# Graph attention on one core: the last band's sums in four banks, its last steps pair by pair of tiles

## The edit

The last band uses four PSUM banks (3 to 6) of two tiles each. Its first 60 steps are multiplied as before, eight tiles to a step. The mean row is then added with four matmuls of 260 columns, and the last four steps, whose weights fill the four slots, are multiplied pair by pair of tiles: all four steps for tiles 0 and 1, then for tiles 2 and 3, and so on. After each pair VectorE takes reciprocals and normalises, ScalarE takes the exponential, VectorE forms max(h, 0) + x beside it and min(exp, 1) - 1 behind it and adds the two. SyncE stores the first three pairs (four DMAs of 32 KB each), SyncE and ScalarE the fourth (two each).

```diff
@@ -122,6 +122,7 @@
 
         ps = ctx.enter_context(nc.psum_tensor("ps", [P, 8, 512], F32))
         acc = [ps[:, 3 * k:3 * k + 3, 0:BANK_TILES * FE].rearrange("p b (t f) -> p b t f", f=FE) for k in range(2)]
+        last_acc = ps[:, 3:7, 0:2 * FE].rearrange("p b (t f) -> p b t f", f=FE)
         zps = [ps[:, 1:3, :], ps[:, 5:7, :]]
 
         def xt_bank(g):
@@ -156,7 +157,8 @@
         weights_ready, weights_used = sem("weights_ready"), sem("weights_used")
         rden_ready, sums_taken = sem("rden_ready"), sem("sums_taken")
         elu_chain, out_ready = sem("elu_chain"), sem("out_ready")
-        last_sums, last_exp, last_chain, last_ready = sem("last_sums"), sem("last_exp"), sem("last_chain"), sem("last_ready")
+        pair_done, last_rden, last_sums, last_exp, last_chain, last_ready = (
+            sem("pair_done"), sem("last_rden"), sem("last_sums"), sem("last_exp"), sem("last_chain"), sem("last_ready"))
 
         g_diag, g_spread = sem("g_diag"), sem("g_spread")
         g_adj, g_adj_free = sem("g_adj"), sem("g_adj_free")
@@ -205,6 +207,12 @@
         def safe(eng):
             eng.wait_ge(flag_ready, 1)
             return eng.value_load(flag[0:1, 0:1], min_val=0, max_val=1) == 1
+
+        def store_pair(eng, pair, groups):
+            for group in groups:
+                part = slice(group * SQ, (group + 1) * SQ)
+                rows = out_runs[group][:, BANDS - 1, pair // 2, pair % 2 * 2 * F:(pair % 2 + 1) * 2 * F]
+                eng.dma_start(rows, obuf[part, pair * 2 * F:(pair + 1) * 2 * F]).then_inc(out_done, 16)
 
         block = ctx.enter_context(nc.Block())
 
@@ -253,13 +261,10 @@
                         band_of_loads(pair * 2 + half, half)
                 band_of_loads(BANDS - 2, 0)
                 band_of_loads(BANDS - 1, 1, rows=False)
-                for h in range(2):
-                    sp.wait_ge(last_ready, h + 1)
-                    for group in (0, 1):
-                        part = slice(group * SQ, (group + 1) * SQ)
-                        sp.dma_start(out_runs[group][:, BANDS - 1, h, :], obuf[part, h * UNIT:(h + 1) * UNIT])\
-                            .then_inc(out_done, 16)
-                sp.wait_ge(out_done, (BANDS - 1) * 64 + 128)
+                for pair in range(4):
+                    sp.wait_ge(last_ready, pair + 1)
+                    store_pair(sp, pair, range(4) if pair < 3 else (0, 1))
+                sp.wait_ge(out_done, (BANDS - 1) * 64 + 256)
 
             def general_path():
                 for k in range(EARLY + 1 + RAW_SLOTS // 2, CHUNKS):
@@ -572,16 +577,13 @@
                 band_of_gates(BANDS - 2, 0)
                 band_of_gates(BANDS - 1, 1, last=True)
 
-                for h in range(2):
-                    act.wait_ge(last_sums, h + 1)
-                    columns = slice(h * UNIT, (h + 1) * UNIT)
+                act.wait_ge(out_ready, BANDS - 1)
+                for pair in range(4):
+                    act.wait_ge(last_sums, pair + 1)
+                    columns = slice(pair * 2 * F, (pair + 1) * 2 * F)
                     nc.scalar.activation(ebuf[:, columns], hbuf[:, columns], ACT.Exp).then_inc(last_exp, 1)
-                for h in range(2):
-                    act.wait_ge(last_ready, h + 1)
-                    for group in (2, 3):
-                        part = slice(group * SQ, (group + 1) * SQ)
-                        act.dma_start(out_runs[group][:, BANDS - 1, h, :], obuf[part, h * UNIT:(h + 1) * UNIT])\
-                            .then_inc(out_done, 16)
+                act.wait_ge(last_ready, 4)
+                store_pair(act, 3, (2, 3))
 
             def general_path():
                 load_unit(act, 0, 3, (2, 3))
@@ -873,27 +875,25 @@
                             steps(band, half, pair)
 
                 def last_band(band):
-                    half = band % 2
-                    reciprocals(band, half)
-                    dve.wait_ge(rden_ready, band + 1)
-                    for t in range(TILES):
-                        k, m = t // BANK_TILES, t % BANK_TILES
-                        ins = nc.vector.tensor_scalar(hbuf[:, t * F:(t + 1) * F], acc[half][:, k, m, 0:F],
-                                                      rden[:, half, k, m:m + 1], None, ALU.mult)
-                        if t % QUAD == QUAD - 1:
-                            ins.then_inc(last_sums, 1)
+                    by = rden[:, 1, :, :].rearrange("p b t -> p (b t)")
                     dve.wait_ge(out_done, band * 64)
-                    for h in range(2):
-                        c = slice(h * UNIT, (h + 1) * UNIT)
-                        dve.wait_ge(last_exp, h + 1)
+                    for pair in range(4):
+                        c = slice(pair * 2 * F, (pair + 1) * 2 * F)
+                        dve.wait_ge(pair_done, pair + 1)
+                        nc.vector.reciprocal(by[:, 2 * pair:2 * pair + 2], last_acc[:, pair, :, F]).then_inc(last_rden, 1)
+                        dve.wait_ge(last_rden, pair + 1)
+                        nc.vector.tensor_tensor(hbuf[:, c].rearrange("p (t f) -> p t f", f=F), last_acc[:, pair, :, 0:F],
+                                                by[:, 2 * pair:2 * pair + 2].unsqueeze(2).to_broadcast([P, 2, F]),
+                                                ALU.mult).then_inc(last_sums, 1)
+                        dve.wait_ge(last_sums, pair + 1)
+                        residual = xs[:, band * TILES + 2 * pair:band * TILES + 2 * pair + 2, :]
+                        nc.vector.scalar_tensor_tensor(obuf[:, c], hbuf[:, c], 0.0, residual.rearrange("p t f -> p (t f)"),
+                                                       ALU.max, ALU.add)
+                        dve.wait_ge(last_exp, pair + 1)
                         nc.vector.tensor_scalar(ebuf[:, c], ebuf[:, c], 1.0, -1.0, ALU.min, ALU.add)\
                             .then_inc(last_chain, 1)
-                        dve.wait_ge(last_chain, 2 * h + 1)
-                        nc.vector.tensor_tensor(ebuf[:, c], ebuf[:, c], hbuf[:, c], ALU.max).then_inc(last_chain, 1)
-                        dve.wait_ge(last_chain, 2 * h + 2)
-                        residual = xs[:, band * TILES + h * QUAD:band * TILES + (h + 1) * QUAD, :]
-                        nc.vector.tensor_tensor(obuf[:, c], ebuf[:, c], residual.rearrange("p t f -> p (t f)"), ALU.add)\
-                            .then_inc(last_ready, 1)
+                        dve.wait_ge(last_chain, pair + 1)
+                        nc.vector.tensor_tensor(obuf[:, c], obuf[:, c], ebuf[:, c], ALU.add).then_inc(last_ready, 1)
 
                 second_words()
                 z_of_products(0)
@@ -1131,6 +1131,38 @@
                                 add_mean(0)
                             multiply(0, c, u, 0, False, last)
 
+                def last_multiply(step, u, tiles, start):
+                    moving = wh[:, bass.ds(step, 1), 0:FD].rearrange("p t f -> p (t f)")
+                    for t in tiles:
+                        ins = nc.tensor.matmul(last_acc[:, t // 2, t % 2, 0:FD], weights[:, u % WT_SLOTS, t * P:(t + 1) * P],
+                                               moving, start=start and t % 2 == 0, stop=False, skip_group_check=True)
+                    return ins
+
+                def last_chunk_of_products(chunk, steps, start=False):
+                    for u in steps:
+                        pe.wait_ge(weights_ready, (BANDS - 1) * BAND_STEPS + chunk * STEPS + (u + 1))
+                        last_multiply(chunk * STEPS + u, u, range(TILES), start and u == 0).then_inc(weights_used, 1)
+
+                def last_band_of_products():
+                    pe.wait_ge(sums_taken, BANDS - 2)
+                    last_chunk_of_products(0, range(STEPS), start=True)
+                    with pe.Fori(1, CHUNKS - 1) as chunk:
+                        last_chunk_of_products(chunk, range(STEPS))
+                    held = STEPS - WT_SLOTS
+                    last_chunk_of_products(CHUNKS - 1, range(held))
+                    pe.wait_ge(mean_rows_ready, 1)
+                    for b in range(4):
+                        nc.tensor.matmul(last_acc[:, b, :, :].rearrange("p t f -> p (t f)"), tiny[:, :],
+                                         mean_rows[:, 0:2, :].rearrange("p t f -> p (t f)"), start=False, stop=False,
+                                         skip_group_check=True)
+                    for pair in range(4):
+                        for u in range(held, STEPS):
+                            step = (CHUNKS - 1) * STEPS + u
+                            if pair == 0:
+                                pe.wait_ge(weights_ready, (BANDS - 1) * BAND_STEPS + step + 1)
+                            ins = last_multiply(step, u, (2 * pair, 2 * pair + 1), False)
+                        ins.then_inc(pair_done, 1)
+
                 def band_of_products(band, half):
                     if not isinstance(band, int) or band > 1:
                         pe.wait_ge(sums_taken, band - 1)
```

(4 more changed lines are left out.)

## What the kernel has to compute

```python
def reference(x, adj, W, a):                  # x 8192x128 f32, adj 8192x8192 int32
    h = maximum(layernorm(x), 0)
    Wh = h @ W
    s1, s2 = Wh @ a[:128, 0], Wh @ a[128:, 0]
    e = leaky_relu(s1[:, None] + s2[None, :], 0.2)
    attention = softmax(where(adj > 0, e, -9e15), axis=1)
    return x + elu(attention @ Wh)
```

## Where the time went without the edit

| what | before |
|---|---|
| time, median of 3 runs | 978.71 us (978.19 to 981.23) |
| span of the profiled execution | 979.1 us |
| TensorE busy | 952.1 us (97%) |
| VectorE busy | 844.5 us (86%) |
| ScalarE busy | 528.7 us (54%) |
| share of TensorE in the chain that ended last | 91% |
| granted TensorE clock, 955.00 to 969.54 us | 1.00 |

### Profiler output for the unedited kernel

How to read it: one execution, slowest core, us unless ns; L and a number is a source line. 1 busy time by engine, 2 the same in 40 slices (tenths; PEclk the granted TensorE clock), 3 DMA queues, 4 the chain that set the end, 5 groups by cost and what they waited for, 6 DMA issues and landing times.

```text
span 979.1 us, 21343 instructions
## 1 busy us (share of the span) xinstructions
PE 952.1 (97%) x8448; PEld 947.5 (97%) x8448; DVE 844.5 (86%) x841; ACT 528.7 (54%) x358; POOL 60.8 (6%) x140
## 2 busy tenths in 40 slices
PE   4899999999999999999999999999999999999996
PEld 3899999999999999999999999999999999999995
DVE  4999889898888988898888988889888988889885
ACT  3778755655456545465446554564544654465520
POOL 3755200000000000000000000000000000000000
PEclk9999999999999999999999999999999999999998
DMA  9999999999999999999999999999999999999700
GB/s 250 315 344 339 327 248 288 335 275 355 331 301 266 307 336 305 278 280 337 325 289 284 273 352 297 301 267 310 330 313 276 267 335 326 290 287 283 224 1 24
DMA packets 276945, 280.73 MB, mean 287 GB/s; under 512 B 9696, under 2 KB 272032, under 8 KB 276896
## 3 DMA queue, kind: packets, MB, share of 16 engines
q1 hardware_dynamic: 140176, 143.48, 53.2%
q10 hardware_dynamic: 136720, 136.63, 50.1%
HBM read 275.84 MB, written 4.23 MB: 286 GB/s over the span
## 4 chain that ended last, share of the span: by engine, by line
PE 91%; DMA 3%; DVE 2%; POOL 1%; issue 1%; ACT 1%; SPq 1%; ACTq 0%; POOLq 0%
PE ps L1056 90%; DMA raw<-in_adj 3%; PE ps L1028 1%; PE ps L1065 0%; PE ps L1018 0%; DVE weights L756 0%; POOL big L305 0%; SPq L187 0%; POOL big L306 0%; DVE big L738 0%; DVE wh L695 0%; DVE big L881 0%; SPq L196 0%; POOL root L331 0%; ACT big L409 0%
## 5 line engine op out<-in xcount | busy, mean ns | idle before, releaser
L1056 PE MATMUL ps<-wh,weights 128*128 (+1 forms) x8064 | 905.0, 275 | 1.1 <-DVE weights L762 1.1
L1056 PEld LDWEIGHTS ps<-wh,weights 128*128 128x128 f32 x8064 | 903.1, 192 | 1.8 <-issue 1.2
L762 DVE SCALAR_TENSOR_TENSOR weights<-big,beta 128x1024 f32<-128x1024 f32 x504 | 636.2, 1274 | 107.2 <-PE ps L1056 105.5
L455 ACT ACTIVATE gate<-raw 128x4096 uint8<-128x4096 int32 x127 | 460.2, 3624 | 361.1 <-DVE big L738 317.0
L738 DVE STREAM_TRANSPOSE big<-gate 128x1024 int32<-128x1024 int32 x128 | 158.5, 1238 | 1.7 <-ACT gate L455 1.7
L482 ACT ACTIVATE big<-ps,rden 128x128 f32<-128x128 f32 x56 | 23.1, 412 | 15.2 <-issue 15.2
L483 ACT ACTIVATE big<-ps,rden 128x128 f32<-128x128 f32 x56 | 23.5, 419 | 0.0
L1079 PE MATMUL ps<-wh,weights 128*128 128x129 f32 x128 | 16.8, 287 | 2.9 <-ACT big L417 2.5
L578 ACT ACTIVATE big<-big 128x512 f32<-128x512 f32 x2 | 1.3, 630 | 33.7 <-DVE big L881 33.7
L1079 PEld LDWEIGHTS ps<-wh,weights 128*128 128x128 f32 x128 | 15.8, 201 | 3.5 <-issue 2.7
L1028 PE MATMUL ps<-wext,big 128*128 128x130 f32 x128 | 17.7, 295 | 0.4 <-issue 0.4
(11 more groups left out here) (98 smaller groups left out, 141.4 us busy)
## 6 DMA issues: line engine op xcount, KB each, us to landing
raw<-in_adj ACTq DMA_DIRECT2D x256, 512.0 KB, 11.1
raw<-in_adj SPq DMA_DIRECT2D x256, 512.0 KB, 11.4
out_x<-obuf SPq DMA_DIRECT2D x28, 128.0 KB, 10.6
big<-r_rows SPq DMA_DIRECT2D x6, 512.0 KB, 14.1
xs<-in_x ACTq DMA_DIRECT2D x16, 128.0 KB, 9.0
xs<-in_x SPq DMA_DIRECT2D x16, 128.0 KB, 10.5
out_x<-obuf SPq DMA_DIRECT2D x4, 64.0 KB, 1.7
out_x<-obuf ACTq DMA_DIRECT2D x4, 64.0 KB, 1.9
```

What stands on the lines that cost most here:

```text
L455: nc.scalar.activation(gate[:, u % GATE_SLOTS, :, :], raw[:, u % RAW_SLOTS, :, :], ACT.Sign)\
L762: nc.vector.scalar_tensor_tensor(weights[:, v % WT_SLOTS, :], rbc[:, half, :], beta[:, bass.ds(jt, 1)], turned_bytes[:, chunk, v // QUAD, ...
L1056: ins = nc.tensor.matmul(acc[half][:, t // BANK_TILES, t % BANK_TILES, 0:FD], weights[:, u % WT_SLOTS, t * P:(t + 1) * P], moving, start=s ...
```

## Forecast, written ahead of the run

TensorE was taken to bound the kernel up to 969.54 us, with a VectorE/ScalarE tail and stores behind it. The tail's gain of 3.7 us less 0.1 for stores gave 3.6 of 978.7: 975.1 us, between 974.3 and 976.2.

## Measured

New time over old: 0.9979, so close to no change.

The changed kernel takes 977.55 us (976.65 to 978.73, 10 runs). The kernel before, run beside it, took 980.45 us over 10 runs (978.15 to 981.32); the 978.71 us known at the time of the prediction were the median of three of them. The medians lie 2.9 us apart. The measured ratio of the two kernels is 0.9979, 95% interval 0.997 to 0.9987: 0.21% faster, which is 2.1 us (1.3 to 2.9).

The account below looks back on a forecast made before the run.

Parts of the forecast that it names:

- TensorE loses nothing: Last four steps on TensorE: the 64 reordered records cost the same, no weight is late, mean matmuls cost about the same.
- The rounds: VectorE's work per pair: 1.91 us each, longer than the 1.79 us between pairs, so VectorE runs behind from the first.
- 2.3 us after TensorE's end: VectorE and ScalarE tail behind TensorE's last matmul: shrinks from 6.00 us to some 2.3 us.
- The last stores keep their 3.56 us, perhaps 0.1 more: End of span after VectorE: stores take 3.56 us as before, perhaps 0.1 more for one queue issuing the third pair's four.
- the named way to the other side: 256-wide operations cost as 512-wide, rounds 2.8 us, twelve stores on one queue delay the last by a microsecond: 979.5 us.

## Afterwards

### Why the prediction was half right

**The measured outcome.** The change makes the kernel 0.21% faster (ratio 0.9979, 0.997 to 0.9987), 2.1 us where 3.6 were forecast, and the main cause is the new order of the multiplications: VectorE's work after TensorE's last matmul fell from 6.02 to 2.00 us. Of these 4.0 us the stores give 1.9 back: from VectorE's last instruction to the end it takes 5.41 us instead of 3.52. In a second trace of the changed kernel they give 1.3 back (4.80 us).

**TensorE loses nothing: right.** The prediction held that the reordered 64 records take the same time and no weight comes late. They run 7.31 us without a gap, and the last weight tile is ready 1.0 us after they start. The four matmuls of the mean row take 0.61 us where three took 0.66. In a kernel whose stores both engines shared, the last four steps put back into their old order made VectorE work 6.02 us alone again, and the time was that of before the change (1.0003) where it had been 0.41% less. So the whole gain hangs on this order.

**The rounds: right in kind, a little too long.** A round (all that VectorE does to a pair of tiles) was put at 1.91 us from the wider operations of the profile before, and VectorE was to fall behind. It takes 1.78 us, because the next reciprocal starts 0.09 us before the last addition ends and the exponential takes 0.42 us, not 0.45. VectorE keeps pace with the 1.79 us between pairs, and 2.3 us after TensorE's end became 2.0.

**"The last stores keep their 3.56 us, perhaps 0.1 more": the step that failed.** The mechanism was in the text (one queue still issues the third pair's four), but its term was mis-sized: 0.1 us was put where 1.9 were measured. The prediction never summed the issues. The profile before had their price, for stores of 64 KB, 0.31 to 0.52 us each (duration ns min/median/max):

```profile
L260 SPq DMA_DIRECT2D out_x<-obuf x4: 314/374/519, 973.8 to 975.9; - x4
```

In the changed kernel four of them, each 0.46 us after the one before it, fill 1.8 us, and a round is 1.78: SyncE, which stores three pairs alone, has no slack at all. Then two of its fourteen issues took 1.07 and 1.54 us, and it was 1.9 us late at the last pair. Fourteen issues of ordinary length would have left it 0.1 to 0.2 us late, by the same sum, which is near what the prediction allowed; what it lacked is that a queue without slack passes every disturbance on to the last store. Arithmetic: 0.3 us won in the rounds, 1.9 lost in the stores against 0.1 allowed, 3.6 + 0.3 - 1.8 = 2.1 us.

**What shows it.** With the same sixteen stores shared by SyncE and ScalarE the stretch after VectorE was 3.94 us and the kernel 0.41% faster than before the change, on another chip 0.37%. With the stores put back to halves of four tiles it was 0.38%. With one store for each of the first three pairs, all else as in the change, 0.37%. So three ways of giving SyncE fewer issues give 3.6 to 4.0 us, which is the size forecast. The intervals of these ratios still overlap the changed kernel's; what sets them apart is the time from TensorE's last matmul to the end, 5.7 to 5.95 us against 6.8 and 7.4 us in its two traces, and the medians, 975.09 to 975.96 us against 977.55 and 977.56. Without the early stores at all, in one run that leaves those rows unwritten, the stretch was 3.77 us.

**The long issues.** They stand where 16 KB of instructions are fetched, 1.3 us before and 1.8 us after TensorE's end. When TensorE was made to wait at the end of its path, both fetches moved behind the wait, and the issues of the first three pairs took 0.31 to 0.45 us. For the last pair's issues the fetches are not shown to be the only cause: one of the four still took 0.81 or 0.86 us. The kernel before has the same fetches at nearly the same distances, but its stores began 4.3 us after TensorE's end, behind both. The change moves the stores into them, and that could not be read from the store's rows of before.

**The time in microseconds.** Two things put 977.55 us above the range of 974.3 to 976.2 us: the gain that is missing, and a start value of 978.71 us from three runs, where ten gave 980.45. By the medians 1.7 us of the 2.4 above the forecast come from the start value and 0.7 from the gain (2.9 us for 3.6); by the ratio and the first trace of each kernel the gain alone is 1.5 us short. The runs don't settle which it is: the first band's end by itself moves by up to 3 us between traces (161.01 to 163.96 us). The start value is no step of the argument; the stores are. And the named way to the other side, operations of 256 columns costing what 512 do, was not the one to fear; its other half, the stores held up by a microsecond, was.

### What to carry to other kernels

Where work is cut finer so that it is finished beside the last matmuls, sum the issues of its stores per queue, start to start, and set them against the time between pieces; a queue whose sum equals it has nothing left for one disturbed issue. Share the stores between two queues, or keep the early ones coarse: here either turned 0.2% into 0.4%. Compare such changes from the last matmul to the end of the span, since the start of a run moves by more than the change does.

### What the runs showed of the hardware

TensorE, when it leaves its path, fetches 16 KB of instructions twice (3.05 to 3.55 us apart where nothing holds it), and an issue of a store by SyncE or ScalarE that starts beside such a fetch can take up to 1.54 us instead of 0.42, though some beside one took 0.31 to 0.39. The Trainium skill, page "Runtime: NRT & Kernel Launch", section "Instruction fetch mechanics", has fetches in blocks of 16 KB and says that a taken branch whose target isn't at hand forces one; the trace agrees in the 16 KB of these two, while other fetches beside them are of 8 KB. That both came later where TensorE's leaving was put off fits the rule; the trace shows no branch. That such a fetch lengthens another engine's store issue is only the traces'.

One store of 128 partitions in four groups took SyncE 0.53 to 0.71 us to issue, and the last one 3.5 us to its last packet; four stores of 32 partitions took 1.8 us to issue and 1.5 to 2.6 us each to land.
